# Attention and fp8 feed-forward with post-norms on 8 cores: the last query chunk in halves, late jobs placed anew, roots on GpSimd

## Chip, cores and metric

One Trainium2 chip, eight cores; each core computes one batch element of the eight. The metric is the device time of the slowest core in microseconds. The kernel before takes 589.24 us (median of three runs, 589.12 to 590.24).

## What is computed

```python
# x: (8, 2048, 1024) f32; 16 heads of 64
q, k = rope(x @ wq.T + bq), rope(x @ wk.T + bk);  v = x @ wv.T + bv
a = softmax(q @ k.T / 8) @ v                      # per head, 2048 keys
y = layernorm(x + a)
z = y + quantize_e4m3(y) @ quantize_e4m3(w).T + bias
out = layernorm(z)                                # both norms over 1024, eps 1e-5
```

## The kernel before

Heads go in pairs (p = 0 to 7) and queries in chunks of 256; a block is one pair and one chunk, and it has 8 steps of 256 keys each. In a step TensorE computes the scores of both heads into one of three PSUM slots, ScalarE takes the exponential of 128x1024 values into PT, and TensorE multiplies it with v into the accumulator ps_pv. Two steps make a period m (256 periods in all), and the projections (K, Q, V jobs) and the feed-forward jobs F(t, half) of tile t of 128 tokens are placed into periods between scores and PV. Pairs 4 to 7 are finished chunk by chunk, so from period 164 on each finished tile goes through the first norm, fp8, transposes, two F jobs of 8 matmuls, the bias (a GpSimd DMA that adds into zf) and the second norm on VectorE, with the logarithms and exponentials of the roots on ScalarE between two softmaxes. The last chunk holds tiles 14 and 15: their statistics can't be closed before the last block's accumulator is normed, so both run in an end part behind the loop, together with the second norms of tiles 12 and 13.

Of the kernel before, what the change touches and what calls it, by code (L numbers as in the profile page):

```python
# [14 lines left out]
NT = S // 128  # L15
# [10 lines left out]
BLOCKS += [(p, c) for c in range(2, 8) for p in range(4, 8)]  # L26
NB = len(BLOCKS)
NSTEP = 8 * NB
NPER = NSTEP // 2
BLOCK_OF = {pc: b for b, pc in enumerate(BLOCKS)}  # L30
FIRST_B = {p: min(b for (q, _), b in BLOCK_OF.items() if q == p) for p in range(NP)}
# [23 lines left out]
def place(job, m0, m1):  # L55

    j = len(JOBS)
    JOBS.append(job)
    JIDX[job] = j
    total = MMS[job[0]]  # L60
    lo = 0
    for m in range(m0, m1):
        hi = total * (m - m0 + 1) // (m1 - m0)
        if hi > lo:
            FILL.setdefault(m, []).append((j, lo, hi))
            lo = hi
    JEND[j] = m1 - 1
# [39 lines left out]
def step(n):  # L107

    return OPENING[n] if n < NOPEN else (n // 8, n % 8)
# [19 lines left out]
FIRST = len(JOBS)  # L129

# [7 lines left out]
F_AT = (172, 176, 180, 184, 196, 200, 204, 208, 222, 226, 232, 236, 248, 252)  # L138
_late = [(164, 4, 2), (166, 5, 2), (168, 6, 2), (188, 7, 2), (212, 4, 3), (214, 5, 3), (216, 6, 3), (218, 7, 3)]
for _t, _m in enumerate(F_AT):  # L140
    while _late and _late[0][0] < _m:
        _m0, _p, _c = _late.pop(0)
        place(("Q", _p, _c), _m0, _m0 + 2)
    T_AT[_t] = _m - 1
    place(("F", _t, 0), _m, _m + 2)
    place(("F", _t, 1), _m + 2, _m + 4)
FILL[NPER + 1] = []
for _t in (14, 15):
    for _h in range(2):
        place(("F", _t, _h), NPER + 1, NPER + 2)  # L150
# [6 lines left out]

JOB_FIRST = set(range(NOPEN // 2 + 1, NPER, 2))
# [10 lines left out]
for _t, (_bn, _rs, _yq) in enumerate(((162, 168, 169), (166, 168, 174), (171, 175, 178), (173, 175, 182),  # L169
                                      (178, 187, 190), (185, 187, 194), (195, 199, 202), (197, 199, 204),  # L170
                                      (209, 212, 214), (210, 212, 224), (226, 229, 230), (227, 229, 234),
                                      (241, 244, 245), (242, 244, 248))):
    at(BN1, _bn, _t)
    at(YQ, _yq, _t)
    if _t % 2 == 0:
        at(RS1, _rs, len(GROUPS))
        GROUPS.append((_t, _t + 1))
for _t, (_bn, _rs, _out) in enumerate(((181, 184, 186), (184, 186, 188), (187, 189, 190), (201, 203, 204),
                                       (205, 207, 208), (211, 213, 218), (221, 223, 224), (223, 225, 228),
                                       (233, 235, 236), (237, 239, 240), (243, 245, 248), (245, 248, 252))):  # L180
    at(BN2, _bn, _t)
    at(RS2, _rs, _t)
    at(OUT, _out, _t)
at(BN2, 255, 12)
GROUPS += [(14,), (15,)]
GROUP_OF = {t: gi for gi, ts in enumerate(GROUPS) for t in ts}
QUARTER_AT = {190: (14, 0), 191: (14, 1), 192: (15, 0), 193: (15, 1)}

EVAC = {}
for _j in range(len(JOBS)):  # L190
    if JEND[_j] < NPER:
        at(EVAC, JEND[_j], _j)

# [5 lines left out]
def bank(j):  # L199

    kind, t, half = JOBS[j]
    if kind == "F" and t == 14:
        return slot(NSTEP - 1), half
    if kind == "F" and t == 15:
        return ("job", 0) if half == 0 else ("pv", 0)
    return SPARE.get(j, ("job", 0))
# [32 lines left out]
for _n in range(NSTEP):  # L239
# [8 lines left out]
NRM_DONE = [n + 1 for n in NRM_READ]  # L248

# [12 lines left out]
def build_nc():  # L262
# [39 lines left out]
    rstd = sb("rstd", (128, 8))  # L302
    xr = sb("xr", (128, NT, D))
# [26 lines left out]
    zf = sb("zf", (128, 4, D), offset=xT_at)  # L330
    yqT = sb("yqT", (128, 2, 512), BF16, offset=wst_at)
# [4 lines left out]
    with ExitStack() as ctx:  # L336
# [8 lines left out]
        z_set = [sem("z_set%d" % c) for c in range(2)]  # L345
# [9 lines left out]
        ones_ok, warm_ok, zeros_ok = map(sem, ("ones_ok", "warm_ok", "zeros_ok"))  # L355
# [18 lines left out]
        def acc_of(b):  # L374
# [15 lines left out]
        def bank_free(e, j):  # L390
# [3 lines left out]
            elif kind == "F" and t == 14:  # L394
                e.wait_ge(exp_done, NSTEP)
            elif kind == "F" and t == 15:
                e.wait_ge(nrm, NRM_READ[NB - 1])

        @block.sync
        def _(e):  # L400
# [36 lines left out]
        def _(e):  # L437
# [33 lines left out]

            for p in range(2, NP):
# [14 lines left out]
            def set_bias(t):  # L487
                e.wait_ge(st_out[t % 4], 16 * (t // 4))
                e.dma_start(out=zf[:, t % 4, :], in_=bf_h).then_inc(z_set[t - TAIL], 16)

            for t in range(12):
                add_bias(t)
            set_bias(14)
            add_bias(12)
            set_bias(15)
            add_bias(13)

        @block.tensor
        def _(e):
            def job_part(j, lo, hi):  # L500
# [3 lines left out]
                if lo == 0:  # L504
# [33 lines left out]
                else:  # L538
# [5 lines left out]
                    for cc in range(lo, hi):  # L544
                        i = e.matmul(ps, yqT8[:, t % 2, cc // 2, :, cc % 2], wfq[:, cc, c2 * 512:(c2 + 1) * 512],  # L545
                                     start=(cc == 0), stop=(cc == NC - 1))
# [3 lines left out]
            def transposes(t):  # L550
# [3 lines left out]
                if t < TAIL:  # L554
                    e.wait_ge(exp_done, 2 * T_AT[t])
                else:
                    e.wait_ge(exp_done, NSTEP + t - TAIL - 2)
# [5 lines left out]
            def scores(n):  # L563
# [23 lines left out]
            def pv(n):  # L587
# [28 lines left out]
            for m in range(-1, NPER + 1):  # L616
# [8 lines left out]
                elif 0 < m < NPER:  # L625
                    scores(2 * m)
                    scores(2 * m + 1)
                for t, at_m in T_AT.items():
                    if at_m == m:
                        transposes(t)  # L630
                if m >= 1 and m not in JOB_FIRST:
                    pv(2 * m - 2)
                    pv(2 * m - 1)
                for j, lo, hi in fill:
                    job_part(j, lo, hi)
                if m in JOB_FIRST:
# [13 lines left out]
        def _(e):  # L650
            def log_of(mv_sem, mv_count, s0, k, rs_sem):
# [3 lines left out]
            def root_of(s0, k, rs_sem, rs_count):  # L655
# [30 lines left out]
            for m in range(-1, NPER):  # L686
# [18 lines left out]
                for t in RS2.get(m, ()):
                    root_of(4 + t % 4, 1, rs2, 2 * t)
# [26 lines left out]
        def _(e):  # L733
# [3 lines left out]
            def evac(j):  # L737
# [23 lines left out]
                else:  # L761
# [4 lines left out]
                    if t < TAIL:  # L766
# [4 lines left out]
                    else:  # L771
                        e.wait_ge(z_sum, t - TAIL + 1)
                        e.tensor_add(zf[:, t % 4, cols], zf[:, t % 4, cols], ps).then_inc(dve_out, 1)

            def late_sum(t):
                e.wait_ge(z_set[t - TAIL], 16)
# [37 lines left out]
            def norm(b):  # L814
                p, c = BLOCKS[b]
                rc = rc_s.ap().rearrange("p (h t one) -> p h t one", h=2, one=1)
                acc = acc_of(b).rearrange("p (h t d) -> p h t d", h=2, d=65)
                on = on_s.ap().rearrange("p (h t d) -> p h t d", h=2, t=2)
# [6 lines left out]
                e.tensor_mul(on, acc[:, :, :, 0:64], rc.to_broadcast([128, 2, 2, 64])).then_inc(nrm, 1)  # L825
                e.wait_ge(nrm, NRM_READ[b])
                e.wait_ge(ld_xr[c], 16)
                xsl = xr.ap()[:, 2 * c:2 * c + 2, 128 * p:128 * p + 128].rearrange("p t (h d) -> p h t d", h=2)
# [40 lines left out]
            def quarter(t, q):  # L869
                if q == 2:  # L870
                    e.wait_ge(nrm, NRM_DONE[BLOCK_OF[5, 7]])
                elif q < 2:
# [3 lines left out]
            def late_stats(t):  # L876
                e.wait_ge(nrm, NRM_DONE[NB - 1])
                quarter(t, 3).then_inc(bn1, 1)
                e.wait_ge(bn1, 3 * t + 1)
                e.wait_ge(bn_q, 6)  # L880
# [3 lines left out]
            def z_stats(t):  # L884
                if t < TAIL:
                    e.wait_ge(z_bias, 16 * (t + 1))
                else:
                    evicted(e, JIDX["F", t, 1])
                e.wait_ge(o_ok, t - 3)
                bn_tile(zf[:, t % 4, :], 4 + t % 4, bn2, 3 * t)  # L890
# [126 lines left out]
```

## Time and profile before

| quantity | value |
|---|---|
| median of three runs | 589.24 us |
| profiled execution, time and span of its slowest core | 588.26 us, 586.5 us |
| TensorE matmul busy over the span | 546.4 us (93%) |
| ScalarE busy | 510.2 us (87%) |
| VectorE busy | 375.2 us (64%) |
| GpSimd busy | 36.9 us (6%) |
| TensorE busy in 380:440, 440:500, 500:560 us | 55.21, 56.95, 54.43 of 60 us each |
| ScalarE busy in the same stretches | 56.86, 56.88, 56.48 us |
| granted clock up to 570 us, and behind it | 1.00, 0.79 |

Busy times count an engine once when its instructions overlap. Softmax is the instruction at L683, scores are L581, PV is L602, and F jobs are L545.

### The profile page before, as it was taken

To read this page: it belongs to the slowest core of one execution; us is meant where nothing else is said; L and a number is where in the kernel's file an instruction comes from. 1 tells how busy PE (TensorE), PEld (TensorE's weight loads), DVE (VectorE), ACT (ScalarE), POOL (GpSimd) and SP (SyncE) were. 2 spreads that over 40 slices of the span, in tenths; PEclk is the share of its full clock that TensorE was granted. 3 is DMA by queue.
4 is the path that set the end of the run, shared out by engine and by line. 5 is a ranking of instruction groups with operands and counts; after the bars stand their busy time and mean duration, and the time that the engine had idled before them with its cause. 6 is when DMAs were issued, how large, how long until landed. Compare 5 with 4: busy or idle time off the path is not lost.

```text
span 586.5 us, 21620 instructions; the slowest of 8 cores (584.3 to 586.5 us)
## 1 busy us (share of the span) xinstructions
PE 546.4 (93%) x8049; PEld 350.7 (60%) x8080; DVE 375.2 (64%) x891; ACT 510.2 (87%) x580; POOL 36.9 (6%) x64
## 2 busy tenths in 40 slices
PE   8688989999999999999999999989989998898983
PEld 3465567567666757767677676556555655554541
DVE  0333756765766666678666786885765676757466
ACT  1477889999999999999899999999999999899943
POOL 9001001000000000100000000001100100100000
PEclk9999999999999999999999999999999999999997
DMA  8999924102300400312301000003342520434353
GB/s 124 194 212 276 304 67 63 32 1 39 56 3 9 84 3 3 62 33 56 56 3 22 19 21 3 2 2 58 90 111 37 134 51 37 115 82 96 106 112 144
DMA packets 14020, 42.84 MB, mean 73 GB/s; under 512 B 1952, under 2 KB 2080, under 8 KB 12896
## 3 DMA queue, kind: packets, MB, share of 16 engines
q0 software_dynamic: 8304, 28.05, 24.5%
q1 hardware_dynamic: 5616, 13.41, 6.8%
q8 instruction: 68, 1.11, 0.8%
q14 instruction: 32, 0.26, 0.2%
HBM read 43.56 MB, written 8.39 MB: 89 GB/s over the span
## 4 chain that ended last, share of the span: by engine, by line
PE 78%; DVE 7%; issue 7%; ACT 4%; DMA 2%; DVEq 1%; ACTq 0%; POOL 0%; POOLq 0%
PE ps_sc L581 21%; PE ps_pv L602 20%; PE ps_j L524 18%; PE ps_j L535 10%; PE ps_j L545 7%; ACT PT L683 4%; DMA xT<-xTc 2%; DVE bn L854 1%; DVE bn L855 1%; PE ps_sc L560 1%; DVE yq L866 1%; DVE on_s L825 1%; PE ps_sc L602 1%; DVE t L800 1%; DVE t L797 0%
## 5 line engine op out<-in xcount | busy, mean ns | idle before, releaser
L683 ACT ACTIVATE PT<-ps_sc 128x1024 bf16<-128x1024 f32 x512 | 495.7, 1025 | 38.0 <-PE ps_sc L581 21.7
L602 PEld LDWEIGHTS ps_pv<-va,PT 128*128 128x128 bf16 x3968 | 145.2, 98 | 57.1 <-issue 42.0
L602 PE MATMUL ps_pv<-va,PT 128*128 128x65 bf16 x3968 | 168.5, 194 | 5.5 <-issue 1.5
L581 PE MATMUL ps_sc<-qT,kT 64*128 64x256 bf16 x2048 | 159.6, 272 | 10.3 <-ACT PT L683 5.4
L581 PEld LDWEIGHTS ps_sc<-qT,kT 64*128 64x128 bf16 x2048 | 78.5, 94 | 69.9 <-issue 54.6
L535 PE MATMUL ps_j<-wv,xT 128*128 128x128 bf16 x1024 | 67.6, 219 | 2.7 <-issue 1.3
L524 PE MATMUL ps_j<-xT,wq 128*128 128x512 bf16 x248 | 63.5, 380 | 1.5 <-ACT raw L676 1.3
L524 PE MATMUL ps_j<-xT,wk 128*128 128x512 bf16 x248 | 63.5, 380 | 0.0
L535 PEld LDWEIGHTS ps_j<-wv,xT 128*128 128x128 bf16 x1024 | 57.7, 98 | 8.9 <-issue 8.9
L797 DVE TENSOR_TENSOR t<-raw,tab_s 128x512 bf16<-128x512 bf16 (+1 forms) x66 | 27.6, 417 | 50.4 <-ACT raw L676 35.9
L545 PE MATMUL ps_j<-wfq,yqT 128*128 128x512 bf16 x203 | 53.5, 380 | 1.5
L759 DVE TENSOR_TENSOR va<-ps_j,bv_s 128x512 bf16<-128x512 f32 x32 | 22.2, 694 | 29.7 <-PE ps_j L535 17.2
L769 DVE SCALAR_TENSOR_TENSOR zf<-xr,rstd,ps_j 128x512 f32<-128x512 f32 x28 | 20.9, 746 | 24.1 <-PE ps_j L545 24.1
L829 DVE TENSOR_TENSOR xr<-xr,on_s 128x256 f32<-128x256 f32 x64 | 27.2, 426 | 11.4 <-DVE on_s L825 11.4
L524 PEld LDWEIGHTS ps_j<-xT,wq 128*128 128x128 bf16 x248 | 19.8, 98 | 23.5 <-issue 8.1
L524 PEld LDWEIGHTS ps_j<-xT,wk 128*128 128x128 bf16 x248 | 19.8, 98 | 21.4 <-issue 5.9
L825 DVE TENSOR_TENSOR on_s<-ps_pv,rc_s 128x256 f32<-128x256 f32 x62 | 26.4, 425 | 6.5
L747 DVE TENSOR_SCALAR raw<-ps_j,bq_s 128x512 bf16<-128x512 f32 x28 | 21.0, 749 | 13.7 <-PE ps_j L524 13.7
L747 DVE TENSOR_SCALAR raw<-ps_j,bk_s 128x512 bf16<-128x512 f32 x28 | 21.0, 749 | 13.7 <-PE ps_j L524 13.7
L545 PEld LDWEIGHTS ps_j<-wfq,yqT 128*128 128x128 fp8e4 x232 | 18.8, 98 | 18.2 <-issue 4.0
L800 DVE STREAM_SHUFFLE t<-t 128x256 f32<-128x256 f32 (+1 forms) x66 | 28.6, 433 | 1.4 <-issue 0.8
L485 POOL DMA_DIRECT2D zf<-bfrep x14 | 12.2, 874 | 245.3 <-DVE zf L769 245.3
(73 smaller groups left out, 312.0 us busy)
## 6 DMA issues: line engine op xcount, KB each, us to landing
xr<-x POOLq DMA_DIRECT2D x8, 1024.0 KB, 49.3
zf<-bfrep POOLq DMA_DIRECT2D x16, 512.0 KB, 5.8
out<-zf SPq DMA_DIRECT2D x15, 512.0 KB, 3.5
xT<-xTc POOLq DMA_DIRECT2D x8, 512.0 KB, 21.0
wst<-wfh SPq DMA_DIRECT2D x16, 256.0 KB, 2.7
wk<-wkg POOLq DMA_DIRECT2D x8, 256.0 KB, 4.5
wq<-wqg POOLq DMA_DIRECT2D x8, 256.0 KB, 5.9
wv<-wvg POOLq DMA_DIRECT2D x8, 256.0 KB, 5.3
```

The source lines that it names most:

```text
L524: i = e.matmul(ps, w[:, cc, :], xT[:, 2 * c:2 * c + 2, cc, :], start=(cc == 0), stop=(cc == NC - 1))
L535: i = e.matmul(ps[:, k * 128:(k + 1) * 128], xT[:, 2 * v + k // 2, cc, (k % 2) * 128:(k % 2 + 1) * 128], wv[:, p % 2, cc, :], start=(m == ...
L545: i = e.matmul(ps, yqT8[:, t % 2, cc // 2, :, cc % 2], wfq[:, cc, c2 * 512:(c2 + 1) * 512], start=(cc == 0), stop=(cc == NC - 1))
L581: i = e.matmul(ps_sc[:, slot(n), half * 512 + k * 256:half * 512 + k * 256 + 256], kT[r0:r0 + 64, p % 4, kt * 128:(kt + 1) * 128], qT[r0:r ...
L602: i = e.matmul(acc_of(b)[:, a:a + 65], PT[:, n % 4, half * 512 + k * 256 + t * 128:half * 512 + k * 256 + (t + 1) * 128], va[:, p % 4, kt, ...
L683: e.activation(PT[:, n % 4, :], ps_sc[:, slot(n), :], AF.Exp, bias=SHIFT, scale=0.125).then_inc(exp_done, 1)
L747: e.tensor_scalar_add(raw[:, u % 2, :], ps, bias_s[:, p:p + 1]).then_inc(dve_out, 1)
L759: e.tensor_add(dst, ps.rearrange("p (t h d) -> p t h d", t=4, d=64), bv.to_broadcast([128, 4, 2, 64])).then_inc(dve_out, 1)
L797: e.tensor_mul(t1[:, 0:w], raw[:, u % 2, 0:w], tab[:, c, 0, at0:at0 + w]).then_inc(rope, 1)
L800: e.stream_shuffle(t3[:, 0:w].bitcast(F32), t2[:, 0:w].bitcast(F32), mask=SWAP).then_inc(rope, 1)
L825: e.tensor_mul(on, acc[:, :, :, 0:64], rc.to_broadcast([128, 2, 2, 64])).then_inc(nrm, 1)
L829: e.tensor_add(xsl, xsl, on).then_inc(nrm, 1)
```

## The change

The last chunk of pairs 4 to 7 (four blocks of 8 steps) becomes eight half blocks of 4 steps: 128 queries and 512 keys in a step, first tile 14 for all four pairs, then tile 15. F(14, 0) moves into the loop; F(14, 1) and tile 15 stay behind it. The 22 filler matmuls before the end part go. Tile 15's bias is put into PSUM by a float32 product of a row of ones and the bias row, ahead of its F matmuls. The 37 late jobs now fill periods 164 to 255 without a gap, 18 of them over three periods and 19 over two. In the loop the roots are an addition and a power on GpSimd instead of a logarithm and an exponential on ScalarE.

```diff
-BLOCKS += [(p, c) for c in range(2, 8) for p in range(4, 8)]
+BLOCKS += [(p, c) for c in range(2, 7) for p in range(4, 8)]
+NWHOLE = len(BLOCKS)
+BLOCKS += [(p, 7) for _ in range(2) for p in range(4, 8)]
...
-F_AT = (172, 176, 180, 184, 196, 200, 204, 208, 222, 226, 232, 236, 248, 252)
-_late = [(164, 4, 2), (166, 5, 2), (168, 6, 2), (188, 7, 2), (212, 4, 3), (214, 5, 3), (216, 6, 3), (218, 7, 3)]
...
+SPANS = ((3, "Q", 4, 2), (3, "Q", 5, 2), (2, "F", 0, 0), (3, "F", 0, 1), (3, "F", 1, 0), (2, "F", 1, 1),
+         (3, "F", 2, 0), (3, "F", 2, 1), (2, "F", 3, 0), (3, "F", 3, 1), (3, "Q", 6, 2), (2, "Q", 7, 2),
+         (3, "F", 4, 0), (3, "F", 4, 1), (2, "F", 5, 0), (3, "F", 5, 1), (3, "F", 6, 0), (2, "F", 6, 1),
+         (3, "Q", 4, 3), (3, "F", 7, 0), (2, "F", 7, 1), (3, "Q", 5, 3), (3, "Q", 6, 3), (2, "Q", 7, 3),
+         (3, "F", 8, 0), (3, "F", 8, 1), (2, "F", 9, 0), (2, "F", 9, 1), (2, "F", 10, 0), (2, "F", 10, 1),
+         (2, "F", 11, 0), (2, "F", 11, 1), (2, "F", 12, 0), (2, "F", 12, 1), (2, "F", 13, 0), (2, "F", 13, 1),
+         (2, "F", 14, 0))
...
+            def root_of(s0, k, rs_sem, rs_count):        # GpSimd
+                e.tensor_scalar(lnv[:, s0:s0 + k], mv.ap()[:, s0:s0 + k, 1:2].rearrange("p k one -> p (k one)"), EPS,
+                                None, ALU.add).then_inc(rs_sem, 1)
+                e.wait_ge(rs_sem, rs_count + 1)
+                e.tensor_tensor(rstd[:, s0:s0 + k], lnv[:, s0:s0 + k], half[:, 0:k], ALU.pow).then_inc(rs_sem, 1)
...
+                if b >= NWHOLE:                          # TensorE, scores
+                    q0 = 256 + 128 * ((b - NWHOLE) // 4)
+                    for k in range(4):
+                        kt = 4 * sub + k
+                        for half in range(2):
+                            r0 = half * 64
+                            i = e.matmul(ps_sc[:, slot(n), half * 512 + k * 128:half * 512 + k * 128 + 128],
+                                         kT[r0:r0 + 64, p % 4, kt * 128:(kt + 1) * 128],
+                                         qT[r0:r0 + 64, QPLACE[p, 3] % 8, q0:q0 + 128],
+                                         start=True, stop=True, tile_position=(r0, 0))
...
-            evicted(e, JIDX["F", TAIL - 1, 1])
-            for _ in range(22):
-                e.matmul(ps_j[:, 0:512], PT[:, 0, 0:128], PT[:, 0, 0:512], start=True, stop=True)
-            transposes(14)
+            def bias_part(j):
+                bank_free(e, j)
+                c2 = JOBS[j][2]
+                e.matmul(bank_of(j), ones_row[:], bias_row[:, c2 * 512:(c2 + 1) * 512], start=True, stop=False)
+
+            (first, _, _), *rest = FILL[NPER + 1]
+            job_part(first, 0, 8)
+            e.wait_ge(ld_row, 16)
+            e.wait_ge(row_ok, 1)
+            for j, _, _ in rest:
+                bias_part(j)
             transposes(15)
-            for j, lo, hi in FILL[NPER + 1]:
+            for j, lo, hi in rest:
                 job_part(j, lo, hi)
...
-            for t in (14, 15):                           # ScalarE, end part
-                rstd_of(bn1, 3 * (t + 1), t % 4, 1, rs1, 2 * GROUP_OF[t])
-            for t in (12, 13, 14):
-                late_out(t)
+            rstd_of(bn1, 3 * NT, 15 % 4, 1, rs1, 2 * GROUP_OF[15])
+            late_out(12)
+            late_out(13)
+            late_out(14)
...
-            for t in (14, 15):                           # VectorE, end part
-                quarter(t, 2).then_inc(bn_q, 1)
+            half_stats(12, 0)
             norm(NB - 1)
-            late_stats(14)
             late_stats(15)
-            e.wait_ge(bn1, 3 * NT)
-            fp8(14)
+            half_stats(12, 1)
             fp8(15)
-            t_evac(14)
+            join_stats(12)
+            evac(JIDX["F", 14, 1])
             t_evac(15)
+            e.wait_ge(bn2, 3 * 13)
             minus_mean(4 + 12 % 4, 1)
-            z_stats(13)
+            half_stats(13, 0)
+            half_stats(13, 1)
+            join_stats(13)
             e.wait_ge(bn2, 3 * 14)
             minus_mean(4 + 13 % 4, 1)
-            late_sum(14)
-            late_sum(15)
-            evac(JIDX["F", 14, 0])
-            evac(JIDX["F", 14, 1])
-            z_stats(14)
+            half_stats(14, 0)
+            half_stats(14, 1)
+            join_stats(14)
+            evac(JIDX["F", 15, 0])
+            half_stats(15, 0)
             e.wait_ge(bn2, 3 * 15)
             minus_mean(4 + 14 % 4, 1)
-            evac(JIDX["F", 15, 0])
             evac(JIDX["F", 15, 1])
-            z_stats(15)
+            half_stats(15, 1)
+            join_stats(15)
```

## Rows read from the trace of the kernel before

**Rows 1.** Timeline, 489 to 502 us: start, length, engine, line, count.
```profile
488.19 3.77 ACT L683 ACTIVATE PT<-ps_sc 128x1024 bf16<-128x1024 f32 x4
...
494.03 0.61 PE L581 MATMUL ps_sc<-qT,kT 64*128 64x256 bf16 x8
...
496.04 0.61 PE L581 MATMUL ps_sc<-qT,kT 64*128 64x256 bf16 x8
```

**Rows 2.** Groups by line and form, 380 to 565 us: busy, mean ns, idle before.
```profile
L683 ACT ACTIVATE PT<-ps_sc 128x1024 bf16<-128x1024 f32 x178 | 172.7, 1031 | 9.9 <-PE ps_sc L581 5.9
```

**Rows 3.** Timeline of the end part, 556 to 587 us.
```profile
562.56 0.41 PE L602 MATMUL ps_pv<-va,PT 128*128 128x65 bf16 x8 [0.30 <-ACT PT L683]
...
564.50 0.17 DVE L823 RECIPROCAL rc_s<-ps_pv 128x4 f32<-128x4 f32 x1
...
572.41 2.48 DVE L777 SCALAR_TENSOR_TENSOR zf<-xr,rstd,zf 128x1024 f32<-128x1024 f32 x2
...
582.26 1.00 DVE L965 TENSOR_SCALAR zf<-zf,mv,rstd 128x512 f32<-128x512 f32 x2 [0.70 <-ACT rstd L657]
```

More of the change, by code:

```diff
@@ L25, with half_of @@
 BLOCKS += [(p, c) for p in range(4, 8) for c in range(2)]
-BLOCKS += [(p, c) for c in range(2, 8) for p in range(4, 8)]
+BLOCKS += [(p, c) for c in range(2, 7) for p in range(4, 8)]
+NWHOLE = len(BLOCKS)
+BLOCKS += [(p, 7) for _ in range(2) for p in range(4, 8)]
 NB = len(BLOCKS)
-NSTEP = 8 * NB
+NSTEP = 8 * NWHOLE + 4 * (NB - NWHOLE)
 NPER = NSTEP // 2
 BLOCK_OF = {pc: b for b, pc in enumerate(BLOCKS)}
+def half_of(p, tile):
+    return NWHOLE + 4 * (tile - 14) + p - 4
 FIRST_B = {p: min(b for (q, _), b in BLOCK_OF.items() if q == p) for p in range(NP)}
@@ L62, in place @@
     for m in range(m0, m1):
-        hi = total * (m - m0 + 1) // (m1 - m0)
+        hi = -(-total * (m - m0 + 1) // (m1 - m0))
         if hi > lo:
@@ L107, in step @@
 def step(n):
-    return OPENING[n] if n < NOPEN else (n // 8, n % 8)
+    if n < NOPEN:
+        return OPENING[n]
+    if n < 8 * NWHOLE:
+        return n // 8, n % 8
+    return NWHOLE + (n - 8 * NWHOLE) // 4, n % 4
 def slot(n):
@@ L117, in last_step @@
 def last_step(b):
-    return max(n for n in range(NOPEN) if OPENING[n][0] == b) if b < 3 else 8 * b + 7
+    if b < 3:
+        return max(n for n in range(NOPEN) if OPENING[n][0] == b)
+    return 8 * b + 7 if b < NWHOLE else 8 * NWHOLE + 4 * (b - NWHOLE) + 3
 for _m, _job in ((-1, ("k", 0, 0)), (-1, ("q", 0, 0)), (0, ("k", 0, 1)), (0, ("q", 0, 1)), (0, ("V", 0, 0)),
@@ L129 @@
 FIRST = len(JOBS)
+LATE = 164
 _rest = [(k, p, c) for k in "KV" for p in range(1, NP) for c in range(4)]
@@ L137 @@
 T_AT = {}
-F_AT = (172, 176, 180, 184, 196, 200, 204, 208, 222, 226, 232, 236, 248, 252)
-_late = [(164, 4, 2), (166, 5, 2), (168, 6, 2), (188, 7, 2), (212, 4, 3), (214, 5, 3), (216, 6, 3), (218, 7, 3)]
[L140 to L146, printed above, removed]
+EARLY = set(range(NOPEN // 2 + 1, LATE, 2))
+SPANS = ((3, "Q", 4, 2), (3, "Q", 5, 2), (2, "F", 0, 0), (3, "F", 0, 1), (3, "F", 1, 0), (2, "F", 1, 1),
[6 rows of a table added]
+_m, _before = LATE, None
+for _length, *_job in SPANS:
+    _job = tuple(_job)
+    if _job[0] == "F" and _job[2] == 0:
+        T_AT[_job[1]] = _before
+    place(_job, _m, _m + _length)
+    _before = _m
+    if _length == 3 and (_m + 1) % 4:
+        EARLY.add(_m + 1)
+    _m += _length
+    EARLY.add(_m - 1)
+assert _m == NPER, _m
 FILL[NPER + 1] = []
-for _t in (14, 15):
-    for _h in range(2):
-        place(("F", _t, _h), NPER + 1, NPER + 2)
+for _t, _h in ((14, 1), (15, 0), (15, 1)):
+    place(("F", _t, _h), NPER + 1, NPER + 2)
 TAIL = 14
@@ L155 @@
         assert _n < deadline(_job), (_job, _n, deadline(_job))
-JOB_FIRST = set(range(NOPEN // 2 + 1, NPER, 2))
 BN1, YQ, BN2, OUT, RS1, RS2 = {}, {}, {}, {}, {}, {}
@@ L165, in at @@
     table.setdefault(m, []).append(what)
[L169 to L172, printed above, removed]
+for _t, (_bn, _rs, _yq) in enumerate(((156, 163, 165), (161, 163, 170), (165, 173, 174), (169, 173, 178),
+                                      (179, 185, 186), (183, 185, 187), (196, 200, 201), (199, 200, 201),
+                                      (209, 215, 222), (209, 215, 229), (229, 232, 233), (231, 232, 237),
+                                      (240, 241, 242), (243, 245, 246))):
     at(BN1, _bn, _t)
     at(YQ, _yq, _t)
-    if _t % 2 == 0:
+    if _t % 2 == 0 or _t > 11:
         at(RS1, _rs, len(GROUPS))
[L177 to L180, printed above, removed]
+        GROUPS.append((_t, _t + 1) if _t < 12 else (_t,))
+at(YQ, 251, 14)
+at(RS1, 249, len(GROUPS))
+GROUPS += [(14,), (15,)]
+GROUP_OF = {t: gi for gi, ts in enumerate(GROUPS) for t in ts}
+for _t, (_bn, _rs, _out) in enumerate(((180, 181, 188), (185, 187, 189), (190, 191, 192), (204, 206, 207),
+                                       (207, 210, 219), (213, 219, 221), (221, 222, 224), (225, 233, 234),
+                                       (237, 240, 244), (241, 244, 246), (246, 248, 249), (249, 251, 252))):
     at(BN2, _bn, _t)
@@ L183 @@
     at(OUT, _out, _t)
[L184 to L187, printed above, removed]
+LATE_STATS, LATE_SUM, SET_BIAS = 248, 253, 252
+QUARTER_AT = {175: (15, 1), 181: (14, 1), 188: (14, 0), 204: (15, 0),
+              244: (14, 2), 252: (15, 2)}
+QUARTERS_DONE = {t: 1 + max(i for i, m in enumerate(sorted(QUARTER_AT)) if QUARTER_AT[m][0] == t) for t in (14, 15)}
 EVAC = {}
@@ L192 @@
         at(EVAC, JEND[_j], _j)
+ROPE = {}
+for _m in range(NOPEN // 2 - 1, NPER):
+    for _j in EVAC.get(_m, ()):
+        if JOBS[_j][0] in "kqKQ":
+            at(ROPE, _m + 1 if _m + 1 in T_AT.values() else _m, _j)
 def on_act(j):
@@ L201, in bank @@
     kind, t, half = JOBS[j]
[L202 to L205, printed above, removed]
+    if kind == "F" and (t, half) == (14, 1):
+        return slot(NSTEP - 2), 0
+    if kind == "F" and (t, half) == (15, 1):
+        return slot(NSTEP - 2), 1
     return SPARE.get(j, ("job", 0))
@@ L238 @@
 K_NEW, V_NEW = {}, {}
-for _n in range(NSTEP):
+for _n in range(8 * NWHOLE):
     _b, _sub = step(_n)
@@ L248 @@
 NRM_DONE = [n + 1 for n in NRM_READ]
+NORM_AT = {(last_step(b) + 1) // 2: b for b in range(3, NB)}
 NQ = 16
@@ L302, in build_nc @@
     rstd = sb("rstd", (128, 8))
+    half = sb("half", (128, 2))
     xr = sb("xr", (128, NT, D))
@@ L310, in build_nc @@
     PT = sb("PT", (128, 4, 1024), BF16)
+    wk_at = top[0]
     wk = sb("wk", (128, 2, NC, 128), BF16)
     wq = sb("wq", (128, 4, NC, 128), BF16)
+    wv_at = top[0]
     wv = sb("wv", (128, 2, NC, 128), BF16)
@@ L330, in build_nc @@
     zf = sb("zf", (128, 4, D), offset=xT_at)
+    bias_row = sb("bias_row", (1, D), offset=wk_at)
+    ones_row = sb("ones_row", (1, 128), offset=wv_at)
     yqT = sb("yqT", (128, 2, 512), BF16, offset=wst_at)
@@ L344, in build_nc @@
         z_bias = sem("z_bias")
-        z_set = [sem("z_set%d" % c) for c in range(2)]
+        z_set, ld_row, row_ok = map(sem, ("z_set", "ld_row", "row_ok"))
         bn_q, neg_m, nm_r, o_act, o_last = map(sem, ("bn_q", "neg_m", "nm_r", "o_act", "o_last"))
@@ L393, in bank_free @@
                 evicted(e, AHEAD[j])
[L394 to L397, printed above, removed]
+            elif kind == "F" and t >= 14:
+                e.wait_ge(exp_done, NSTEP - 1)
         @block.sync
@@ L416, in _ @@
                 load_wf(q)
+            e.wait_ge(job_mm, JIDX["K", NP - 1, 3] + 1)
+            e.dma_start(out=bias_row[:], in_=bf_h[0:1, :]).then_inc(ld_row, 16)
             def store(i, c0, c1):
@@ L470, in _ @@
                 load_xr(c)
+            e.memset(half[:], -0.5).then_inc(half_ok, 1)
             for p in range(2, NP):
@@ L488, in set_bias @@
                 e.wait_ge(st_out[t % 4], 16 * (t // 4))
[L489 to L496, printed above, removed]
+                e.dma_start(out=zf[:, t % 4, :], in_=bf_h).then_inc(z_set, 16)
+            e.wait_ge(half_ok, 1)
+            def root_of(s0, k, rs_sem, rs_count):
[3 more added lines that the diff above has]
+                e.tensor_tensor(rstd[:, s0:s0 + k], lnv[:, s0:s0 + k], half[:, 0:k], ALU.pow).then_inc(rs_sem, 1)
+            e.wait_ge(job_mm, JIDX["V", NP - 1, 3] + 1)
+            e.memset(ones_row[:], 1.0).then_inc(row_ok, 1)
+            for m in range(LATE - 2, NPER):
+                for gi in RS1.get(m, ()):
+                    ts = GROUPS[gi]
+                    e.wait_ge(bn1, 3 * (ts[-1] + 1))
+                    if ts[0] >= 4:
+                        e.wait_ge(dve_out, DVE_EVACS[JIDX["F", ts[-1] - 4, 1]])
+                    root_of(ts[0] % 4, len(ts), rs1, 2 * gi)
+                for t in RS2.get(m, ()):
+                    e.wait_ge(bn2, 3 * (t + 1))
+                    root_of(4 + t % 4, 1, rs2, 2 * t)
+                for t in range(TAIL):
+                    if JEND[JIDX["F", t, 1]] == m:
+                        add_bias(t)
+                if m == SET_BIAS:
+                    set_bias(14)
         @block.tensor
@@ L503, in job_part @@
                 ps = bank_of(j)
-                if lo == 0:
+                if lo == 0 and job[:2] != ("F", 15):
                     bank_free(e, j)
@@ L545, in job_part @@
                         i = e.matmul(ps, yqT8[:, t % 2, cc // 2, :, cc % 2], wfq[:, cc, c2 * 512:(c2 + 1) * 512],
-                                     start=(cc == 0), stop=(cc == NC - 1))
+                                     start=(cc == 0 and t < 15), stop=(cc == NC - 1))
                 if hi == total:
@@ L574, in scores @@
                     e.wait_ge(rope, 4 * (q_unit(p, c) + 1))
+                if b >= NWHOLE:
[8 more added lines that the diff above has]
+                                         start=True, stop=True, tile_position=(r0, 0))
+                    i.then_inc(sc_done, 1)
+                    return
                 if K_NEW[k_unit(p, sub)] == n:
@@ L594, in pv @@
                     e.wait_ge(nrm, NRM_READ[b - 1 if b > 3 else 0])
+                if b >= NWHOLE:
+                    for k in range(4):
+                        kt = 4 * sub + k
+                        for half in range(2):
+                            i = e.matmul(acc_of(b)[:, 65 * half:65 * half + 65],
+                                         PT[:, n % 4, half * 512 + k * 128:half * 512 + (k + 1) * 128],
+                                         va[:, p % 4, kt, half * 65:half * 65 + 65],
+                                         start=(kt == 0 and half == 0), stop=(kt == NT - 1 and half == 1),
+                                         skip_group_check=True)
+                    i.then_inc(pv_done, 1)
+                    return
                 if V_NEW[JIDX["V", p, sub // 2]] == n:
@@ L627, in _ @@
                     scores(2 * m + 1)
+                if m >= 1 and m not in EARLY:
+                    pv(2 * m - 2)
+                    pv(2 * m - 1)
                 for t, at_m in T_AT.items():
@@ L630, in _ @@
                         transposes(t)
-                if m >= 1 and m not in JOB_FIRST:
+                for j, lo, hi in fill:
+                    job_part(j, lo, hi)
+                if m in EARLY:
                     pv(2 * m - 2)
                     pv(2 * m - 1)
-                for j, lo, hi in fill:
-                    job_part(j, lo, hi)
-                if m in JOB_FIRST:
-                    pv(2 * m - 2)
-                    pv(2 * m - 1)
-            evicted(e, JIDX["F", TAIL - 1, 1])
-            for _ in range(22):
-                e.matmul(ps_j[:, 0:512], PT[:, 0, 0:128], PT[:, 0, 0:512], start=True, stop=True)
-            transposes(14)
+            def bias_part(j):
[8 more added lines that the diff above has]
+                bias_part(j)
             transposes(15)
-            for j, lo, hi in FILL[NPER + 1]:
+            for j, lo, hi in rest:
                 job_part(j, lo, hi)
@@ L765, in evac @@
                     cols = slice(c2 * 512, (c2 + 1) * 512)
-                    if t < TAIL:
+                    if t != TAIL:
                         if t >= 4:
@@ L815, in norm @@
                 p, c = BLOCKS[b]
-                rc = rc_s.ap().rearrange("p (h t one) -> p h t one", h=2, one=1)
+                nt = 2 if b < NWHOLE else 1
+                t0 = 2 * c if b < NWHOLE else 14 + (b - NWHOLE) // 4
+                rc = rc_s.ap()[:, 0:2 * nt].rearrange("p (h t one) -> p h t one", h=2, one=1)
                 acc = acc_of(b).rearrange("p (h t d) -> p h t d", h=2, d=65)
-                on = on_s.ap().rearrange("p (h t d) -> p h t d", h=2, t=2)
+                on = on_s.ap()[:, 0:128 * nt].rearrange("p (h t d) -> p h t d", h=2, t=nt)
                 k = 3 * NORMS.index(b)
@@ L869, in quarter @@
             def quarter(t, q):
-                if q == 2:
-                    e.wait_ge(nrm, NRM_DONE[BLOCK_OF[5, 7]])
-                elif q < 2:
+                if q >= 2:
+                    e.wait_ge(nrm, NRM_DONE[half_of(2 * q + 1, t)])
+                else:
                     e.wait_ge(nrm, NRM_DONE[BLOCK_OF[3, 7]])
@@ L876, in late_stats, with half_stats, join_stats @@
             def late_stats(t):
-                e.wait_ge(nrm, NRM_DONE[NB - 1])
                 quarter(t, 3).then_inc(bn1, 1)
                 e.wait_ge(bn1, 3 * t + 1)
-                e.wait_ge(bn_q, 6)
+                e.wait_ge(bn_q, QUARTERS_DONE[t])
                 e.wait_ge(yq_ok, t - 3)
                 e.bn_aggr(mv[:, t % 4, :], bnq[:, t - TAIL, :]).then_inc(bn1, 2)
-            def z_stats(t):
-                if t < TAIL:
+            def half_stats(t, half):
+                if t >= TAIL:
+                    evicted(e, JIDX["F", t, half])
+                elif half == 0:
                     e.wait_ge(z_bias, 16 * (t + 1))
[L887 to L890, printed above, removed]
+                if half == 0:
+                    e.wait_ge(o_ok, t - 3)
+                e.bn_stats(bn[:, 4 + t % 4, 6 * half:6 * half + 6],
+                           zf[:, t % 4, 512 * half:512 * half + 512]).then_inc(bn2, 1)
+            def join_stats(t):
+                e.wait_ge(bn2, 3 * t + 2)
+                e.bn_aggr(mv[:, 4 + t % 4, :], bn[:, 4 + t % 4, :]).then_inc(bn2, 1)
             def minus_mean(s0, k):
@@ L916, in _ @@
                     norm(0)
-                elif m > NOPEN // 2 and m % 4 == 0:
-                    norm(m // 4 - 1)
-                if m >= NOPEN // 2 - 1:
-                    for j in EVAC.get(m, ()):
-                        if j in UNITS:
-                            rope_unit(UNITS.index(j))
+                elif m in NORM_AT:
+                    norm(NORM_AT[m])
+                for j in ROPE.get(m, ()):
+                    rope_unit(UNITS.index(j))
                 for q, part in QUANT_AT.get(m, ()):
                     quant(q, part)
+                if m == LATE_STATS:
+                    late_stats(14)
                 for i in BN1.get(m, ()):
```

39 lines of the change are left out of this document (11 added, 28 removed).

## Prediction

> The change acts on the last 92 periods and on the end part.
>
> In the loop a period with four matmuls of a job lasts 2.01 us (scores at 494.03 and 496.04): TensorE bounds it. Without a job ScalarE does: four softmaxes in 3.77 us start (3.77 - 1.03) / 3 = 0.91 us apart, so such a period takes 1.83 us [rows 1, 2]. Before, 72 of the 92 periods hold a job: 72 x 2.01 + 20 x 1.83 = 181 us. After, 54 periods hold a third of a job, whose TensorE work falls under ScalarE's 1.83, and 38 hold half of one: 54 x 1.83 + 38 x 2.01 = 175 us, 6 less. The roots leave ScalarE, worth under 1 us since it waits 9.9 us there anyhow [rows 2]. Against this the last 16 periods have twice as many score matmuls, each with its own weights; I put 0.15 us on a period, an estimate, so 2.5 us. The loop gives 3.5 us.
>
> The end part lasts 23.5 us, from the last PV at 562.97 to 586.5 [rows 3]. VectorE, in order, sets it. The reciprocal now starts at once and not 1.5 us late, and the norm halves (0.5 us). One fp8 conversion and one statistics chain leave (1.6 us), the late sums (2.48 us) and one eviction of 0.7 us too, with statistics of tile 14 staying; the statistics of tile 12 come back in (1.4 us, partly hidden behind the root). I sum 5.5 us saved, with TensorE's fillers gone costing nothing, as F(14, 1) and the bias products keep it at work.
>
> Together 9 us: 580.2 us.
>
> The strongest way to the other side: the GpSimd root is slow and sits in front of fp8 and of the output, so that VectorE, and TensorE behind it, waits about 1 us for each of 26 roots; with the dearer scores this gives 26 - 9, about 17 us more, 606 us.
>
> I expect 580.2 us, range 574.5 to 586; faster 0.89, same 0.03, slower 0.08.

## The result and the profile after

The changed kernel takes 580.95 us (median of four runs) against 589.18 us before; the ratio is 0.9862, 95% interval 0.9847 to 0.9878, so 8.2 us less. Three of the four runs lie at 580.67 to 581.05 us; the fourth was a slow one of 615.66 us, in which two cores took 611 to 614 us at a lower clock, and the ratios here leave such runs out. The forecast of 580.2 us was 0.75 us off.

The page of after: header, sections 1 and 2, and three groups.

```profile
span 579.2 us, 21923 instructions; the slowest of 8 cores (574.8 to 579.2 us)
...
PE 548.4 (95%) x8190; PEld 353.2 (61%) x8190; DVE 375.3 (65%) x902; ACT 504.5 (87%) x540; POOL 57.5 (10%) x107
...
PE   7689989999999999999999999999999999999994
...
PEclk9999999999999999999999999999999999999996
...
L766 ACT ACTIVATE PT<-ps_sc 128x1024 bf16<-128x1024 f32 x512 | 491.0, 1027 | 41.2 <-PE ps_sc L652 22.7
...
L652 PE MATMUL ps_sc<-qT,kT 64*128 64x256 bf16 x1920 | 147.7, 272 | 6.8 <-ACT PT L766 3.0
...
L607 PE MATMUL ps_j<-wfq,yqT 128*128 128x512 bf16 x240 | 65.4, 389 | 1.3 <-DVE yqT L857 0.7
```

The profiled execution took 580.85 us. Its spans run from 574.8 to 579.2 us, median 576.6; before from 584.3 to 586.5, median 586.0. So a middle core won 9.4 us and the slowest 7.3: the cores lie further apart.

The starts of the 512 softmaxes in the trace cut the span into stretches (medians over the eight cores, us, each kernel's profiled run; a period is two softmaxes, and softmax 328 opens period 164):

| kernel | softmax 24 to 328 | 328 to 480 | 480 to 511 | softmax 511 to the end |
|---|---|---|---|---|
| before | 311.6 | 158.0 | 30.5 | 25.3 |
| after | 312.4 | 149.7 | 35.2 | 19.2 |
| jobs respread, roots on GpSimd, last chunk whole | 311.6 | 149.4 | 33.0 | 24.0 |
| after, dead roots on ScalarE | 312.5 | 150.9 | 34.8 | 19.2 |
| after, six fillers in the end part | 311.6 | 149.7 | 35.0 | 18.9 |
| before, last scores of 128 columns | 311.8 | 158.0 | 31.7 | 25.2 |
| after, jobs of three periods made dense | 311.6 | 162.6 | 35.1 | 19.4 |
| after, transposes ahead of PV | 311.6 | 149.8 | 35.1 | 19.2 |

Where the new placing works, the windows of after read so (length, then busy time and instructions of each engine, granted clock, DMA):

```profile
380.00:440.00 60.00, 58.38 (x841) 34.98 (x841) 40.03 (x90) 57.58 (x63) 8.92 (x14) 1.00 0.29 64
440.00:500.00 60.00, 58.43 (x862) 35.53 (x859) 40.99 (x89) 57.34 (x62) 9.30 (x16) 1.00 0.31 72
```

TensorE is busy 116.8 of these 120 us; before it was 55.21 and 56.95, together 112.2. The same row as in [rows 2], in after:

```profile
L766 ACT ACTIVATE PT<-ps_sc 128x1024 bf16<-128x1024 f32 x179 | 169.1, 1037 | 11.7 <-PE ps_sc L652 5.1 <-PE ps_sc L640 4.7
```

ScalarE still waits for scores, 11.7 us against 9.9. So ScalarE hasn't become the only limit; there are fewer full periods and more light ones. Of the 91 periods from 164 on, 64 lasted about 2.01 us before and 13 about 1.82; after, 23 and 43. One spell of the new pattern in after (timeline, one core), a Q job laid over three periods as 3, 3 and 2 matmuls:

```profile
469.04 0.81 PE L586 MATMUL ps_j<-xT,wq 128*128 128x512 bf16 x3
...
469.95 0.61 PE L652 MATMUL ps_sc<-qT,kT 64*128 64x256 bf16 x8
...
470.49 0.82 PE L586 MATMUL ps_j<-xT,wq 128*128 128x512 bf16 x3
...
471.75 0.61 PE L652 MATMUL ps_sc<-qT,kT 64*128 64x256 bf16 x8
...
472.29 0.61 PE L586 MATMUL ps_j<-xT,wq 128*128 128x512 bf16 x2
...
473.33 0.61 PE L652 MATMUL ps_sc<-qT,kT 64*128 64x256 bf16 x8
```

Scores start at 469.95, 471.75 and 473.33: 1.80 us for a period with three job matmuls, 1.58 for one with two, under ScalarE's 1.82 to 1.83. In [rows 1] the period with four took 2.01.

The end part of after, the slowest core:

```profile
560.23 0.42 PE L670 MATMUL ps_pv<-va,PT 128*128 128x65 bf16 x8 [0.27 <-ACT PT L766]
...
560.82 0.17 DVE L896 RECIPROCAL rc_s<-ps_pv 128x2 f32<-128x2 f32 x1 [0.17 <-PE ps_pv L670]
...
565.09 0.58 PE L619 MATMUL ps_sc<-eyebf_s,yq 128*128 128x128 bf16 x4 [0.81 <-DVE yq L939]
...
566.42 3.57 PE L607 MATMUL ps_j<-wfq,yqT 128*128 128x512 bf16 x8 [0.74 <-DVE yqT L857]
...
569.78 2.90 PE L607 MATMUL ps_sc<-wfq,yqT 128*128 128x512 bf16 x8
...
572.86 0.75 DVE L840 SCALAR_TENSOR_TENSOR zf<-xr,rstd,ps_sc 128x512 f32<-128x512 f32 x1 [1.03 <-PE ps_sc L607]
...
575.41 1.00 DVE L1046 TENSOR_SCALAR zf<-zf,mv,rstd 128x512 f32<-128x512 f32 x2 [0.70 <-ACT rstd L744]
```

Set beside [rows 3]: the reciprocal follows the last PV by 0.17 us where it stood 1.5 us back, the late sums are gone from this part, and from the last PV's end to the span's end it is 18.55 us instead of 23.53. But eight F matmuls of tile 15 take 3.57 us, and VectorE waits 1.03 us for the eight behind them. The slowest core, whose lines these are, had its clock at half here; the next sections come back to that.

### The profile page after: what moved, and what is told of

Its sections match the earlier page's. It is cut to its first block, busy times and chain, and to the rows that moved or that the text cites. A ratio compares the mean times of both kernels' runs of the same rounds, so it can differ in the third digit from the quotient of the medians.

```text
span 579.2 us, 21923 instructions; the slowest of 8 cores (574.8 to 579.2 us)
## 1 busy us (share of the span) xinstructions
PE 548.4 (95%) x8190; PEld 353.2 (61%) x8190; DVE 375.3 (65%) x902; ACT 504.5 (87%) x540; POOL 57.5 (10%) x107
## 4 chain that ended last, share of the span: by engine, by line
PE 81%; issue 6%; DVE 6%; ACT 3%; DMA 2%; DVEq 1%; POOL 0%; ACTq 0%; POOLq 0%
PE ps_pv L684 21%; PE ps_sc L652 20%; PE ps_j L586 17%; PE ps_j L597 11%; PE ps_j L607 8%; ACT PT L766 3%; DMA wq<-wqg 2%; PE ps_sc L640 1%; PE ps_pv L670 1%; DVE on_s L898 1%; DVE raw L818 1%; PE ps_sc L619 1%; DVE t L871 1%; DVE bn L927 1%; DVE t L868 1%
## 5 line engine op out<-in xcount | busy, mean ns | idle before, releaser
L684 PEld LDWEIGHTS ps_pv<-va,PT 128*128 128x128 bf16 x3712 | 137.2, 97 | 56.2 <-issue 39.7
L684 PE MATMUL ps_pv<-va,PT 128*128 128x65 bf16 x3712 | 159.4, 194 | 6.2 <-issue 1.8
L652 PE MATMUL ps_sc<-qT,kT 64*128 64x256 bf16 x1920 | 147.7, 272 | 6.8 <-ACT PT L766 3.0
L652 PEld LDWEIGHTS ps_sc<-qT,kT 64*128 64x128 bf16 x1920 | 74.4, 94 | 62.8 <-issue 48.2
L607 PE MATMUL ps_j<-wfq,yqT 128*128 128x512 bf16 x240 | 65.4, 389 | 1.3 <-DVE yqT L857 0.7
L868 DVE TENSOR_TENSOR t<-raw,tab_s 128x512 bf16<-128x512 bf16 (+1 forms) x66 | 27.5, 417 | 49.1 <-ACT raw L759 35.7
L902 DVE TENSOR_TENSOR xr<-xr,on_s 128x256 f32<-128x256 f32 (+1 forms) x68 | 27.8, 409 | 11.8 <-DVE on_s L898 11.8
L840 DVE SCALAR_TENSOR_TENSOR zf<-xr,rstd,ps_j 128x512 f32<-128x512 f32 x29 | 21.6, 745 | 19.2 <-PE ps_j L607 19.0
L898 DVE TENSOR_TENSOR on_s<-ps_pv,rc_s 128x256 f32<-128x256 f32 (+1 forms) x66 | 27.0, 409 | 7.2 <-DVE rc_s L896 0.5
L818 DVE TENSOR_SCALAR raw<-ps_j,bq_s 128x512 bf16<-128x512 f32 x28 | 21.0, 750 | 12.4 <-PE ps_j L586 12.2
L869 DVE TENSOR_TENSOR t<-raw,tab_s 128x512 bf16<-128x512 bf16 (+1 forms) x66 | 27.1, 410 | 0.0
```

What stands on the lines that cost most here:

```text
L652: i = e.matmul(ps_sc[:, slot(n), half * 512 + k * 256:half * 512 + k * 256 + 256], kT[r0:r0 + 64, p % 4, kt * 128:(kt + 1) * 128], qT[r0:r ...
L684: i = e.matmul(acc_of(b)[:, a:a + 65], PT[:, n % 4, half * 512 + k * 256 + t * 128:half * 512 + k * 256 + (t + 1) * 128], va[:, p % 4, kt, ...
L818: e.tensor_scalar_add(raw[:, u % 2, :], ps, bias_s[:, p:p + 1]).then_inc(dve_out, 1)
L868: e.tensor_mul(t1[:, 0:w], raw[:, u % 2, 0:w], tab[:, c, 0, at0:at0 + w]).then_inc(rope, 1)
L869: e.tensor_mul(t2[:, 0:w], raw[:, u % 2, 0:w], tab[:, c, 1, at0:at0 + w]).then_inc(rope, 1)
L902: e.tensor_add(xsl, xsl, on).then_inc(nrm, 1)
```

## The experiments

**Respread jobs and GpSimd roots alone.** The kernel before with the new placing of jobs, statistics and transposes and with the new roots; the last chunk in whole blocks and the end part as before.

```diff
 # after.py's SPANS, EARLY, tables, GpSimd root_of; but
-         (2, "F", 14, 0))
+         )
 # BLOCKS, the fillers, transposes(14), late_sum(14), late_sum(15) behind the loop: as before
```

> The kernel before with only the late jobs respread over the periods and the roots on GpSimd: the last chunk is in whole blocks again, and the end part (tiles 14 and 15 both behind the loop, 22 fillers, bias by DMA) is that of before. Theory: most of the loop's gain comes from the spreading, 8.3 us between softmax 328 and softmax 480 (158.0 us before, 149.7 after), and stays here; the stretch from softmax 480 to 511 falls from 35.2 us to about 32.5, and the end part is back at 23.7 us instead of 17.6. So about 3.5 us above the changed kernel: 584.5 us. Rival, the halves and the end part that they allow carry the change and the spreading only moves work: 588 us or more.

Measured: 582.49 us against 589.01, ratio 0.989 (0.9872 to 0.9908). The stretch from softmax 328 to 480 keeps the whole gain (149.4 us). So the respreading with the roots is worth 6.5 us, and the halves with the new end part about 1.6 us on top (ratios 0.989 and 0.9862, whose intervals overlap). The end part fell from 25.3 to 24.0 us although its code is that of before: with the jobs of tile 13 a period or two earlier, VectorE was free when the last PV ended, and the reciprocal followed 0.18 us behind it (558.17 us on the core below, the last PV ending at 557.99) where it had stood 1.5 us back. Its timeline still has VectorE's late sums and sixteen F matmuls for tile 14 ahead of tile 15:

```profile
563.75 3.61 PE L584 MATMUL ps_sc<-wfq,yqT 128*128 128x512 bf16 x16
...
566.10 2.48 DVE L804 SCALAR_TENSOR_TENSOR zf<-xr,rstd,zf 128x1024 f32<-128x1024 f32 x2
...
575.95 1.00 DVE L990 TENSOR_SCALAR zf<-zf,mv,rstd 128x512 f32<-128x512 f32 x2 [0.70 <-ACT rstd L696]
```

**Dead roots on ScalarE.**

```diff
+                dead_ks = [len(GROUPS[gi]) for gi in RS1.get(m, ())] + [1 for t in RS2.get(m, ())]
+                for k in dead_ks:
...
+                    e.activation(dead[:, col[0]:col[0] + k], one[:, 0:k], AF.Ln, bias=EPS, scale=1.0)
+                    col[0] += k
                 if m >= 0:
                     softmax(2 * m + 1)
+                for k in dead_ks:
+                    e.activation(dead[:, col[0]:col[0] + k], one[:, 0:k], AF.Exp, bias=0.0, scale=-0.5)
+                    col[0] += k
```

> The changed kernel, but ScalarE also issues, at the places of the roots in the loop, as many small activations (21 logarithms and 21 exponentials) on a constant, whose results nobody reads. Theory: ScalarE has room in the periods where TensorE sets the pace, so the roots' leaving was worth little: less than 1 us more, 581 to 582 us. Rival, ScalarE's relief is what shortened the loop: each of 42 instructions delays the next softmax by about 0.09 us (a logarithm at 495.50, the softmax behind it at 495.59), 3.8 us more, 584.7 us.

Measured: 580.71 us, ratio 0.986 (0.9837 to 0.9883), the same as without them. The two groups of dead instructions, and the softmax beside them:

```profile
L769 ACT ACTIVATE PT<-ps_sc 128x1024 bf16<-128x1024 f32 x178 | 170.8, 1038 | 10.4 <-PE ps_sc L655 4.6 <-PE ps_sc L643 4.2
...
L790 ACT ACTIVATE dead<-one 128x1 f32<-128x1 f32 (+1 forms) x20 | 4.3, 216 | 0.0
L785 ACT ACTIVATE dead<-one 128x1 f32<-128x1 f32 (+1 forms) x20 | 4.2, 208 | 0.0
```

From softmax 328 to 480 it took 150.9 us, 1.2 more, which the time doesn't resolve. So relieving ScalarE of 42 small instructions isn't the cause. What waits the real roots put on ScalarE when they hang on VectorE's statistics wasn't tried.

**Fillers in the end part.**

```diff
                 bias_part(j)
+            e.wait_ge(exp_done, NSTEP)
+            for _ in range(3):
+                e.matmul(ps_sc[:, slot(NSTEP - 1), 0:512], PT[:, 0, 0:128], PT[:, 0, 0:512], start=True, stop=True)
             transposes(15)
+            for _ in range(3):
+                e.matmul(ps_sc[:, slot(NSTEP - 1), 0:512], PT[:, 0, 0:128], PT[:, 0, 0:512], start=True, stop=True)
```

> The changed kernel with three filler matmuls of 512 columns ahead of the transposes of tile 15 and three behind them, so that TensorE is busy while VectorE works. Theory: seven of eight cores fell to half the clock in the end part for lack of such fillers (core 3, without a fall, has an end part of 17.4 us, core 0 one of 18.55), so the clock holds, all end parts come to about 17.4 us, and the time falls by 0.5 to 1.2 us: about 580 us. Rival, VectorE's order sets the end part anyhow, or the clock falls all the same: no difference, 581 us.

Measured: 579.11 us, ratio 0.9835 (0.9816 to 0.9855), beside 0.9862 without them; the intervals just overlap. The trace shows what the fillers do. Timeline of a core of this kernel:

```profile
563.43 0.82 PE L736 MATMUL ps_sc<-PT 128*128 128x512 bf16 x3
...
564.30 0.38 PE L619 MATMUL ps_sc<-eyebf_s,yq 128*128 128x128 bf16 x4
...
564.52 0.81 PE L739 MATMUL ps_sc<-PT 128*128 128x512 bf16 x3
...
565.43 1.89 PE L607 MATMUL ps_j<-wfq,yqT 128*128 128x512 bf16 x8
```

Eight F matmuls take 1.89 us instead of 3.57. Seven of eight cores now keep the full clock until tile 15's matmuls are done; without fillers one did. The longest end part fell from 20.1 to 19.1 us (from softmax 511), the middle one from 19.2 to 18.9. So of the 1.8 us between the two medians about 1 us at most lies in the end part; the rest lies ahead of it, where the two kernels are the same. How often the clock falls without fillers varies: four of eight cores kept it in the profile with the dead roots, one in that with the dense jobs and none in that with the transposes ahead of PV, so 6 of 32 cores with the four profiles together, and 7 of 8 with fillers.

**Score matmuls of 128 columns in the kernel before.**

```diff
+                        if b >= NB - 4:
+                            continue
                         i = e.matmul(ps_sc[:, slot(n), half * 512 + k * 256:half * 512 + k * 256 + 256],
...
+                    for qh, half in ((0, 0), (0, 1), (1, 0), (1, 1)) if b >= NB - 4 else ():
+                        r0 = half * 64
+                        at0 = half * 512 + k * 256 + qh * 128
+                        i = e.matmul(ps_sc[:, slot(n), at0:at0 + 128],
...
```

> The kernel before with one thing changed: in the last four blocks (32 steps) each score matmul of 256 columns is two of 128 columns, each with its own weights, so 16 instead of 8 in a period. The prediction's term: 0.15 us a period over 16 periods, 2.4 us more, 591.6 us. Rival, columns set the price and weight loads hide (with halves a period with four job matmuls took 2.04 us against 2.01): 0.5 us more at most, 589.5 us, and what the last 16 periods cost above that are waits of the half blocks.

Measured: 590.3 us, ratio 1.0032 (1.0013 to 1.0051), 1.3 us more by the medians and 1.9 by the ratio. By the time alone the prediction's term seems nearly met; the trace says otherwise. Three cores took 30.6 us from softmax 480 to 511, 0.1 more than before; the other five took 31.6 to 32.8. Windows of one of the five, then of one of the three, which is 3.9 us ahead, so that the lines match nearly one to one:

```profile
537.00:541.00 4.00, 1.78 (x36) 1.26 (x37) 2.11 (x5) 3.62 (x5) 0.00 (x0) 0.86 0.41 109
541.00:545.00 4.00, 3.87 (x64) 3.25 (x65) 2.09 (x5) 2.96 (x5) 0.00 (x0) 0.50 0.01 4
```

```profile
533.00:537.00 4.00, 3.23 (x72) 2.45 (x72) 2.65 (x7) 4.00 (x6) 0.00 (x0) 1.00 0.43 116
537.00:541.00 4.00, 3.04 (x70) 2.20 (x64) 2.79 (x6) 4.00 (x8) 0.00 (x0) 1.00 0.00 0
```

In the first window the one core runs 36 matmuls and the other 72. The timeline of the core that lost time has a hole there, in the middle of one group of eight score matmuls:

```profile
538.85 0.29 PE L590 MATMUL ps_sc<-qT,kT 64*128 64x128 bf16 x4 [0.18 <-ACT PT L692]
541.06 0.40 PE L590 MATMUL ps_sc<-qT,kT 64*128 64x128 bf16 x4 [1.93 <-issue]
```

Four of the five cores stood idle for 1.93 us in front of the very same matmul, in period 244, and the trace names no releaser; the other four cores didn't. On these four the granted clock went to 0.50, on two of them inside the hole and on two 0.5 and 1.3 us behind it, and period 244 took 3.1 to 3.7 us instead of 2.0. The fifth core (31.6 us) has no such hole; its clock fell at 542.5 us, behind an idle time of 0.5 us that a core with a full clock has too. So on the cores without a disturbance the extra weight loads cost nothing, and what the time shows is the hole and the fallen clock. What makes the hole stays open. Before, with scores of 256 columns, and in after, which has a job in every one of these periods, no core has it, and none fell there.

**Dense jobs.**

```diff
-    place(_job, _m, _m + _length)
+    place(_job, _m, _m + 2)
```

> The changed kernel, but each of the 18 jobs that has three periods puts its eight matmuls into the first two of them (4, 4, 0 instead of 3, 3, 2); every other placing stays. Theory: a period of four job matmuls lasts 2.01 us and one of three or fewer 1.82, so each of the 18 spans gets 0.38 us longer: the stretch from softmax 328 to 480 comes back from 149.7 us to 156.5, and the time to 587.5 us. Rival, the loop's gain came from the transposes' new place behind PV and from the roots, not from the density of the jobs: under 2 us more, 583 us at most.

Measured: 592.92 us against 588.17, ratio 1.0072 (1.0052 to 1.0092): about 12 us over the changed kernel, and slower than the kernel before. The rival falls. Cores without a fallen clock took 161.8 us from softmax 328 to 480, 12.1 more than after where 6.8 were expected; 50 to 53 periods of a core lasted about 2.01 us (23 in after) and 9 about 1.82 (43). Some 28 more full periods at 0.19 us are 5.3 us of it. The rest are waits (who waited for whom on the slowest core, 370 to 570 us: total, times, longest):

```profile
ACT PT L766 <- PE ps_sc L652: 13.5, 22, 1.8
DVE raw L818 <- PE ps_j L586: 13.3, 7, 3.4
...
PE ps_pv L684 <- DVE on_s L898: 12.2, 10, 1.9
```

PV waits 12.2 us for the accumulator's norm; in after, over 370 to 562 us on its slowest core, 1.3. Five periods (167, 193, 194, 225, 226) are 0.7 to 1.3 us longer than in after, 5.5 together. Six cores also show the clock at half for a while inside the loop, behind PV's waits of 1.9 us in periods 194 and 226; that cost up to 1.7 us in this stretch.

**Transposes ahead of PV.**

```diff
+                for t, at_m in T_AT.items():
+                    if at_m == m:
+                        transposes(t)
                 if m >= 1 and m not in EARLY:
                     pv(2 * m - 2)
                     pv(2 * m - 1)
-                for t, at_m in T_AT.items():
-                    if at_m == m:
-                        transposes(t)
```

> The changed kernel with the transposes issued ahead of PV again in their period, as before, and nothing else. Rival of the spreading: before, TensorE stood 4.9 us idle ahead of the transposes (2.6 for the exponential, 2.3 for fp8), after 0.2, so the new order is worth 4 to 5 us: 585.5 us. Theory: ScalarE, with scores in three slots ahead, covers these gaps wherever a period isn't full, so the order is worth 1 us or less: 581 to 582 us.

Measured: 579.64 us against 588.17, ratio 0.9853 (0.9838 to 0.9868): the same as after, with 149.8 us in the stretch. This order is worth nothing that the time resolves.

## Why the prediction was right, and where a step of it missed

The forecast was 9 us less, to 580.2 us, in two terms; the kernel took 580.95 us, 8.2 us less (ratio 0.9862, 0.9847 to 0.9878).

**The main cause is how thinly the late jobs lie over the periods.** The forecast counted periods (two softmaxes each; softmax 328 opens period 164): 2.01 us with four job matmuls, where TensorE sets the pace, and 1.83 us with three or fewer, where ScalarE does, and from 72 full and 20 empty periods turned into 38 full and 54 light ones it had 6 us. The runs bear this out. With only the respread jobs and the new roots, the kernel took 582.49 us against 589.01; from softmax 328 to 511 that is 149.4 + 33.0 = 182.4 us against 158.0 + 30.5 = 188.5, 6.1 us less. With the changed kernel's jobs of three periods squeezed into two and nothing else, it took 592.92 us, about 12 more, so the gain went and more with it: about 28 more full periods at 0.19 us are 5.3 us, five periods grew by 5.5 us together through waits, and the clock fell on six cores. And two rivals are worth nothing that the time resolves: 42 small activations put back on ScalarE, 580.71 us; the transposes ahead of PV again, 579.64 us. The new places of the statistics and evictions, and of PV beside the jobs, weren't varied alone; the count of periods gives 8.0 of the 8.3 us won there and leaves little for them. What transposes and waits add to a period, which the forecast left out on both sides, happened to cancel: the periods of 164 to 239 sum to 150.5 us before (64 x 2.01 + 12 x 1.82) and 142.5 after (22 x 2.01 + 54 x 1.82), and 158.0 and 149.7 were measured, 7.5 and 7.2 us above. It isn't a constant price: before, 12 periods of this stretch were longer than 2.1 us, one of them 3.53; after, 16 were, none over 2.6. That the sums agree is luck.

**The price of the half blocks had the right size and the wrong reason.** The forecast put 0.15 us on each of 16 periods, 2.5 us, for score matmuls with their own weights. From softmax 480 to 511 the halves cost 35.2 - 33.0 = 2.2 us, 0.2 of it for the job F(14, 0) that they bring into period 254. But with the scores of the kernel before cut into 128 columns in its last blocks, the three cores without a disturbance lost 0.1 us in all (the other five lost 1.1 to 2.3 us, four of them through an idle time of 1.93 us ahead of one score matmul, whose cause stays open, and all five through a fallen clock), and in the changed kernel a full half-block period took 2.04 us against 2.01. Most of the rest is waits of single periods: 2.72 and 2.63 us at periods 250 and 252 with halves, 2.01 in both without. The second of these holds fp8 and the transposes of tile 14, which halves bring into the loop; in the first TensorE stood idle 0.5 us (on the slowest core) with no releaser that the trace names, and that stays open.

**The end part was a little better than forecast, on a middle core.** The forecast had 5.5 us. Measured from softmax 511 it is 25.3 to 19.2, 6.1 us, of which 1.3 came with the respread jobs, since the end part with its old code took 24.0 us then, and 4.8 from the halves and the new order. So the term "the norm starts at once", 1.5 us, needed no halves: with the respread jobs alone the reciprocal already followed the last PV by 0.18 us. That the norm starts at once, and that late sums, one fp8 and one eviction leave VectorE, is in the timeline.

**The step that failed: fillers gone, costing nothing.** The forecast said that F(14, 1) and the bias products would keep TensorE at work. They didn't keep its clock: on seven of eight cores the granted clock was at half (1.2 GHz) for some of tile 15's sixteen matmuls, and eight of them took 3.57 us on the slowest core and 1.89 on the one core that kept 2.4 GHz; the end parts, from the last PV, were 18.55 and 17.40 us. So the fall cost 1.0 to 1.1 us where the clock was at half for 6.8 us (three cores), and 0.3 us or less where it was for 3.4 us (four cores); the forecast had nothing. Ahead of the fall, on the slowest core, TensorE had run eight F matmuls and two float32 products of one row (2.0 us), where the kernel before had run 22 fillers; the clock fell at 565.0 us, in the 0.8 us for which TensorE then stood idle ahead of the transposes, and 0.7 us of idle time followed behind them. Six fillers in these gaps gave 579.11 us (ratio 0.9835 against 0.9862; the intervals just overlap), of which the end part explains about 1 us, and seven of eight cores kept the clock. In four profiles without fillers 6 of 32 did. The Trainium skill, "TensorE: Matmul & The Clock Gate", section "What's actually happening", says that the throttled state is the default and that activity releases it; the traces agree in that the clock fell while TensorE stood idle and that more cores kept it with fillers. Its section "Back-to-back issue gap" gives N / 2.4 + 2.5 ns for the isolated gap between warm matmuls, about 216 ns at 512 columns; the eight in 1.89 us agree: with 0.38 us for a single one, (1.89 - 0.38) / 7 = 216 ns, and at half clock the weight loads followed each other every 0.42 us.

**Why 8.2 and not 9.4.** The middle core's span fell by 9.4 us, but the time is that of the slowest, whose stretch from softmax 24 to 328 took 314.9 us where the middle one took 312.4, and whose end part had the fallen clock. Before, the slowest stood 0.5 us above the middle core, after 2.6. What makes a core lose 1 to 3 us in the stretch that the change doesn't touch wasn't tried; before, two cores took 313.5 us there, and which core is the slowest differs from run to run.

**The strongest way to the other side**, a GpSimd root slow enough to hold VectorE about 1 us for each of 26 roots, didn't come. GpSimd computes them in 21 pairs of an addition and a power; a power took 0.57 to 0.97 us, and VectorE waited for one only twice, 1.5 us together.

## What to carry to other kernels

Where two engines share a loop and filler work is laid into it by hand, count each period's cost on both and take the larger. Here filler work spread so thinly that the period stayed under the other engine's pace was nearly free (1.82 us a period), and the same work packed tight cost 0.19 us for each full period and new waits besides. When padding matmuls are taken out of a latency-bound tail, read the granted clock of every core there before calling them useless. And when a cost term comes out right in size, check that its reason did: here the split matmuls were free on the cores that nothing disturbed, and the waits of the finer blocks were not. Look at single cores for this: the time of the slowest showed 1.3 us, and it was an idle time and a fallen clock on some of them.

## What the runs showed of the hardware

- The granted clock can fall inside the loop. With scores of 128 columns in periods without a job, five of eight cores went to 0.50 near 540 us and took 1.1 to 2.3 us more in that stretch; four of them stood idle 1.93 us ahead of one and the same matmul, just before the fall or while it came, with no releaser that the trace names, and the fifth did not. With jobs packed into two periods, six cores fell about 1 us behind a wait of 1.9 us of TensorE for a norm, and two had the same waits without a fall. Two cores of the kernel before fell near 490 us, for 1.5 us of time, with idle times of 0.4 and 0.5 us ahead that a core without a fall has too.
- In the end part without fillers, with an idle time of 0.8 us ahead of the transposes and 0.7 behind them, 6 of 32 cores kept the clock, and with six matmuls of 512 columns in the gaps 7 of 8 did. The same work kept it on one core and lost it on the next.
- Two 0.2 us activations beside two softmaxes cost almost no time: 42 of them added 1.2 us to the loop. A small one overlaps the softmax ahead of it: in the kernel before, a logarithm started at 495.50 us, the softmax ahead of it ended at 495.60 and the next one started at 495.59.
- GpSimd's addition and power on 128x1 or 128x2 take 0.21 to 0.70 and 0.57 to 0.97 us, against about 0.2 us each (up to 0.3) for ScalarE's logarithm and exponential; off the critical path that was no loss, as VectorE waited 1.5 us in all for a root.
